# A Mamba block with a gated feed-forward: a ring of five for the B and C rows, a first unit by halves, and a last unit summed in PSUM

**Profile.** How to read it: one execution, slowest core, us unless ns; L and a number is a source line. 1 busy time by engine, 2 the same in 40 slices (tenths; PEclk the granted TensorE clock), 3 DMA queues, 4 the chain that set the end, 5 groups by cost and what they waited for, 6 DMA issues and landing times.

```text
span 892.7 us, 9275 instructions
## 1 busy us (share of the span) xinstructions
PE 831.3 (93%) x2462; PEld 397.6 (45%) x2462; DVE 870.4 (97%) x920; ACT 719.3 (81%) x1233; POOL 843.9 (95%) x416
## 2 busy tenths in 40 slices
PE   8989989999999999999999999999999999988996
PEld 5434434453444445344343444445344453433543
DVE  6999999999999999999999999999999999999997
ACT  5887868878888887888788888887888788877786
POOL 2999999999999999999999999999999999999994
PEclk9999999999999999999999999999999999998999
DMA  4645456464555565655565655565564555555521
GB/s 130 221 153 191 144 154 201 143 206 151 188 180 166 178 191 165 197 170 179 164 195 166 197 172 165 181 187 175 182 176 162 169 171 166 166 179 162 180 70 36
DMA packets 58965, 150.16 MB, mean 168 GB/s; under 512 B 5498, under 2 KB 22946, under 8 KB 58914
## 3 DMA queue, kind: packets, MB, share of 16 engines
q1 hardware_dynamic: 54098, 143.78, 49.8%
q0 software_dynamic: 3168, 5.77, 3.6%
q10 hardware_dynamic: 1648, 0.03, 0.1%
HBM read 138.55 MB, written 5.24 MB: 161 GB/s over the span
## 4 chain that ended last, share of the span: by engine, by line
DVE 36%; issue 20%; ACT 14%; POOL 11%; PE 10%; DMA 7%; DVEq 0%; POOLq 0%; ACTq 0%; SPq 0%
DVE h L927 24%; POOL prod L425 7%; DVE dbu L820 7%; DMA bc<-bc_scratch 6%; PE y_acc L1103 5%; ACT da L737 3%; PE misc L1189 3%; POOL dbu L436 3%; ACT hn L544 2%; DVE bn L810 2%; ACT L560 2%; ACT dt L513 2%; ACT xz L685 1%; DVE yg L831 1%; ACT L564 1%
## 5 line engine op out<-in xcount | busy, mean ns | idle before, releaser
L425 POOL TENSOR_TENSOR prod<-h,bc 128x1024 f32<-128x1024 f32 x253 | 598.8, 2433 | 29.5 <-DVE h L927 29.5
L927 DVE TENSOR_TENSOR_SCAN h<-da,dbu 128x512 f32<-128x512 f32 x512 | 593.3, 1202 | 7.2 <-ACT da L737 5.3
L1103 PE MATMUL y_acc<-prod,ident 128*128 128x512 f32 x1020 | 481.3, 602 | 24.8 <-POOL prod L425 24.7
L737 ACT ACTIVATE da<-dt,neg_a 128x512 f32<-128x512 f32 x512 | 348.2, 686 | 145.4 <-DVE h L927 144.0
L1103 PEld LDWEIGHTS y_acc<-prod,ident 128*128 128x128 f32 x1020 | 184.8, 191 | 261.0 <-issue 175.5
L820 DVE TENSOR_TENSOR dbu<-dtu_ps,bc 128x1024 f32<-128x1024 f32 x178 | 213.4, 1200 | 3.2 <-DMA bc<-bc_scratch 2.9
L436 POOL TENSOR_TENSOR dbu<-dtu,bc 128x1024 f32<-128x1024 f32 x76 | 184.4, 2427 | 0.0
L1189 PE MATMUL misc<-hT,tap_wT 128*128 128x512 f32 (+1 forms) x240 | 115.9, 597 | 6.4 <-ACT hT L513 4.6
L1189 PEld LDWEIGHTS misc<-hT,tap_wT 128*128 128x128 f32 x240 | 44.4, 190 | 67.7 <-issue 49.3
L1142 PE MATMUL misc<-xz,xp_wT 128*128 128x512 f32 x60 | 29.7, 617 | 11.3 <-ACT gates L693 11.0
L444 POOL TENSOR_TENSOR dtu<-dt,xz 128x1024 f32<-128x1024 f32 x15 | 35.5, 2364 | 0.0
(11 more groups left out here) (194 smaller groups left out, 739.7 us busy)
## 6 DMA issues: line engine op xcount, KB each, us to landing
bc<-bc_scratch SPq DMA_DIRECT2D x127, 1024.0 KB, 5.4
xr<-in_L_attn_x SPq DMA_DIRECT2D x16, 256.0 KB, 3.0
out<-o SPq DMA_DIRECT2D x15, 256.0 KB, 2.3
x<-xr POOLq DMA_DIRECT2D x11, 256.0 KB, 7.3
o<-x POOLq DMA_DIRECT2D x11, 256.0 KB, 7.4
bc_scratch<-low SPq DMA_DIRECT2D x16, 64.0 KB, 4.9
bc<-bc_scratch SPq DMA_DIRECT2D x1, 512.0 KB, 3.9
h<-in_L_attn_in_proj_w SPq DMA_DIRECT2D x2, 128.0 KB, 3.7
```

Source lines behind the costliest of these rows:

```text
L425: nc.gpsimd.tensor_tensor(prod[:, t % PROD_RING], h[:, t % H_RING], c_row(t), ALU.mult).then_inc(prod_made, 1)
L737: nc.scalar.activation(da[:, half], dt[:, u % 2, half], ACT.Exp, scale=neg_a[:, half, s:s + 1]).then_inc(da_made, 1)
L927: nc.vector.tensor_tensor_scan(h[:, t % H_RING, half], da[:, half], dbu[:, t % DBU_RING, half], 0.0, ALU.mult, ALU.add).then_inc(scanned, 1)
L1103: last = nc.tensor.matmul(y_acc[:, half], ident[:], prod[:, t % PROD_RING, half], start=False, stop=(s == S - 1 or (t, half) == (STEPS - 2 ...
```

**Old kernel.**

| | before |
|---|---|
| time, median of 3 | 894.67 us (894.3 to 894.93) |
| profiled execution, its own time | 894.63 us |
| its span | 892.7 us |
| VectorE busy | 870.4 us (97%) |
| GpSimd busy | 843.9 us (95%) |
| TensorE busy | 831.3 us (93%) |
| ScalarE busy | 719.3 us (81%) |
| granted TensorE clock, mean | 0.994 |
| load of `bc`, issue to landing | 5.4 us median, x127 |

**Task.**

```python
def _selective_scan(u, dt, A, Bm, Cm, D):
    dA = jnp.exp(dt[..., None] * A)
    dBu = (dt * u)[..., None] * Bm[:, :, None, :]
    def combine(e1, e2):
        a1, b1 = e1
        a2, b2 = e2
        return (a2 * a1, a2 * b1 + b2)
    _, h = jax.lax.associative_scan(combine, (dA, dBu), axis=1)
    y = jnp.einsum('blds,bls->bld', h, Cm)
    return y + u * D

def _mamba(x, in_proj_w, conv_w, conv_b, x_proj_w, dt_proj_w, dt_proj_b, A_log, D, out_proj_w):
    xz = jnp.einsum('bld,ed->ble', x, in_proj_w)
    xin, z = jnp.split(xz, 2, axis=-1)
    xc = jax.nn.silu(_causal_depthwise_conv(xin, conv_w, conv_b))
    dbl = jnp.einsum('bld,ed->ble', xc, x_proj_w)
    dt, Bm, Cm = jnp.split(dbl, [DT_RANK, DT_RANK + D_STATE], axis=-1)
    dt = jax.nn.softplus(jnp.einsum('blr,dr->bld', dt, dt_proj_w) + dt_proj_b)
    A = -jnp.exp(A_log)
    y = _selective_scan(xc, dt, A, Bm, Cm, D)
    y = y * jax.nn.silu(z)
    return jnp.einsum('bld,ed->ble', y, out_proj_w)

# attention-like part (with its own layernorm, gamma and beta, and residual):
#   attn(x) = x + _mamba(_layernorm(x) * ... , ...)
# feed-forward part:
#   x_prev = x shifted by one row; xr, xk = mixes of x and x_prev by mu_r, mu_k
#   ffn(x) = sigmoid(xr @ W_r.T) * (square(relu(xk @ W_k.T)) @ W_v.T)
x = x + _layernorm(attn(_layernorm(x)))
x = x + _layernorm(ffn(_layernorm(x)))
```

**Patch.**

- `BC_RING` goes from 4 to 5 slots, and a group of rows is loaded 8 instead of 6 states ahead in the program of the DMA queue. The wait on `prod_made` moves with the ring.
- First unit: the four transposes of `hn` go to two banks, and ScalarE makes `first_hT` by halves, each released by its two transposes; the matmul into `dtu_ps[:, 1]` is split in the same way and comes ahead of the turns of the small weights. VectorE makes `low` by halves, and the matmuls of `dt` are split in the same way. The copy of `tap_wT` goes from VectorE to ScalarE.
- Last unit: `xs` (x scaled by the first layernorm) is made for it on ScalarE in the loop (step 253), as for the other units, and TensorE adds it to the output projection in PSUM. VectorE then takes the statistics straight from PSUM, and the four operations that made `v` are gone.
- The subtraction of the mean in the last unit is one operation per pair of tiles with the mean broadcast (after the projection), and one for all four tiles (after the feed-forward), instead of one operation for each tile.

```diff
--- before.py
+++ after.py
@@ -32,7 +32,8 @@
 H_RING = 5
 DBU_RING = 5
 PROD_RING = 4
-BC_RING = 4
+BC_RING = 5
+ROWS_AHEAD = 8
 PER_GROUP = 2
 X_RING = 6
 STAT_RING = 6
@@ -94,7 +95,7 @@
                               "silu", "dtu")} | {"hn": 2, "bn_front": 3, "log_var": 2, "rstd": 2}
 
 
-AFTER = {"x_scale": LAST, "v_out": LAST, "take_o": KEPT[0], "bn_out": KEPT[0], "o_scale": KEPT[0], "out_add": KEPT[0], "out_store": KEPT[0]} | {
+AFTER = {"v_out": LAST, "take_o": KEPT[0], "bn_out": KEPT[0], "o_scale": KEPT[0], "out_add": KEPT[0], "out_store": KEPT[0]} | {
     name: LAST for name in ("gate_y", "outproj", "take_v", "bn_attn", "x1_scale", "x1_add", "bn_mid", "f_scale", "back_tr",
                             "ft", "key", "key_out", "key_sq", "gate", "tanh", "value")}
 PLACED = WEIGHTS | {("value_out", 250, 1): KEPT[0], ("value_out", 254, 0): KEPT[1]}
@@ -263,7 +264,7 @@
         kept_o, kept_n13, kept_n14, kept_out = sem("kept_o"), sem("kept_n13"), sem("kept_n14"), sem("kept_out")
         kept_stats, kept_ln, kept_rstd, kept_shifted, last_sum = (sem("kept_stats"), sem("kept_ln"), sem("kept_rstd"),
                                                                   sem("kept_shifted"), sem("last_sum"))
-        last_y, last_yg, last_attn, last_v, last_c = sem("last_y"), sem("last_yg"), sem("last_attn"), sem("last_v"), sem("last_c")
+        last_y, last_yg, last_attn, last_c = sem("last_y"), sem("last_yg"), sem("last_attn"), sem("last_c")
         last_x1, last_f, last_tr, last_ft = sem("last_x1"), sem("last_f"), sem("last_tr"), sem("last_ft")
         last_scaled, last_mixed = sem("last_scaled"), sem("last_mixed")
         last_key, last_relu, last_key_sq, last_gate = sem("last_key"), sem("last_relu"), sem("last_key_sq"), sem("last_gate")
@@ -362,10 +363,10 @@
                     if u > 0:
                         sp.wait_ge(drained[bank_of("xproj", u)], count_of("xproj", u))
                     else:
-                        sp.wait_ge(first_low, 1)
+                        sp.wait_ge(first_low, 2)
                     sp.dma_start(scratch[u].rearrange("k s l -> (k s) l"),
                                  low[RANK:RANK + 2 * S, :]).then_inc(bc_stored[u % 2], 16)
-                first = t + 6
+                first = t + ROWS_AHEAD
                 if first % PER_GROUP == 0 and 0 <= first < STEPS:
                     g, u, s = first // PER_GROUP, first // S, first % S
                     sp.wait_ge(bc_stored[u % 2], 16 * (u // 2 + 1))
@@ -705,9 +706,12 @@
             act.wait_ge(a_in, 16)
             nc.scalar.activation(neg_a[:], a_log[:], ACT.Exp).then_inc(a_made, 1)
             act.wait_ge(w_front_in, 3 * 16)
-            act.wait_ge(first_tr, 1)
-            nc.scalar.activation(first_hT[:], dtu_ps[:, 0], ACT.Identity, bias=gamma_beta[:, 1:2],
-                                 scale=gamma_beta[:, 0:1]).then_inc(first_ht, 1)
+            for part in range(2):
+                act.wait_ge(first_tr, part + 1)
+                nc.scalar.activation(first_hT[:, 2 * part * P:2 * (part + 1) * P], (misc[1] if part else dtu_ps[:, 0])[:, 0:2 * P],
+                                     ACT.Identity, bias=gamma_beta[:, 1:2], scale=gamma_beta[:, 0:1]).then_inc(first_ht, 1)
+            act.wait_ge(taps_turned, 1)
+            nc.scalar.activation(tap_wT[:, 0], da[:, 0].rearrange("p (k d) -> p k d", d=P), ACT.Identity).then_inc(taps_kept, 1)
             log_var(1)
             rstd(1)
             nc.scalar.preload_act_table_set(SILU_TANH_SET)
@@ -873,8 +877,6 @@
             x_ready(dve, 1)
             dve.wait_ge(first_hn, TILES)
             statistics(xr[:, 1], 12, bn_front, 1)
-            dve.wait_ge(taps_turned, 1)
-            nc.vector.tensor_copy(tap_wT[:, 0], da[:, 0].rearrange("p (k d) -> p k d", d=P)).then_inc(taps_kept, 1)
             dve.wait_ge(first_in, 1)
             nc.vector.tensor_scalar(xz[:, 0, 0, 1], dtu_ps[:, 1], conv_taps[:, 1, TAPS - 1:TAPS], None,
                                     ALU.mult).then_inc(first_conv1, 1)
@@ -892,11 +894,13 @@
             dve.wait_ge(w_small_in, 4 * 16)
             nc.vector.tensor_scalar(one_minus_mu[:], mix_mu[:], -1.0, 1.0, ALU.mult, ALU.add).then_inc(mu_made, 1)
             dve.wait_ge(first_xproj, 1)
-            nc.vector.tensor_copy(low[:], misc[1][:]).then_inc(first_low, 1)
+            for part in range(2):
+                cols = slice(2 * part * P, 2 * (part + 1) * P)
+                nc.vector.tensor_copy(low[:, cols], misc[1][:, cols]).then_inc(first_low, 1)
             dve.wait_ge(in_z_turned, 1)
             nc.vector.tensor_copy(z_wT[:], y_acc[:, 0, P:3 * P].rearrange("p (k d) -> p k d", d=P)).then_inc(in_z_kept, 1)
             dve.wait_ge(shift_made, 2)
-            dve.wait_ge(first_tr, 1)
+            dve.wait_ge(first_tr, 2)
             for j in range(TILES):
                 made = nc.vector.tensor_scalar(hn[:, j], xr[:, 1, j], r[:, 1, 12 + j:13 + j], shift[:, 1, 12 + j:13 + j],
                                                ALU.mult, ALU.add)
@@ -954,23 +958,18 @@
             kept_statistics(4, KEPT[0])
             kept_statistics(5, KEPT[0]).then_inc(kept_stats, 1)
             dve.wait_ge(x1_scaled, u)
-            dve.wait_ge(rstd_made, u + 1)
-            for j in range(TILES):
-                dve.wait_ge(last_attn, j + 1)
-                nc.vector.scalar_tensor_tensor(out=v[:, j, :], in0=xr[:, u % X_RING, j, :],
-                                               scalar=r[:, u % STAT_RING, 16 + j:17 + j],
-                                               in1=(da if j < 2 else dtu_ps)[:, j % 2, 0:P], op0=ALU.mult,
-                                               op1=ALU.add).then_inc(last_v, 1)
-                if j % 2 == 1:
-                    dve.wait_ge(last_v, j + 1)
-                    late_statistics(v, 0, j // 2)
-            dve.wait_ge(late_stats, 2)
-            for j in range(TILES):
-                nc.vector.tensor_scalar(v[:, j, :], v[:, j, :], late_mean[:, j:j + 1], None, ALU.subtract).then_inc(last_c, 1)
+            attn = lambda part: (dtu_ps if part else da)[:, :, 0:P]
+            middle = lambda first, count: late_mean[:, first:first + count].unsqueeze(2).to_broadcast([P, count, P])
+            for part in range(2):
+                dve.wait_ge(last_attn, 2 * part + 2)
+                nc.vector.bn_stats(late_bn[:, part, :], attn(part).rearrange("p j d -> p d j")).then_inc(late_stats, 1)
+            for part in range(2):
+                dve.wait_ge(late_stats, part + 1)
+                nc.vector.tensor_tensor(v[:, 2 * part:2 * part + 2], attn(part), middle(2 * part, 2), ALU.subtract).then_inc(last_c, 1)
             dve.wait_ge(late_rstd, 1)
             sum_ready(dve, out_made, u - X1_RING)
             for j in range(TILES):
-                dve.wait_ge(last_c, j + 1)
+                dve.wait_ge(last_c, j // 2 + 1)
                 nc.vector.scalar_tensor_tensor(out=x1[:, ring, j], in0=v[:, j, :], scalar=late_r[:, j:j + 1],
                                                in1=xr[:, u % X_RING, j, :], op0=ALU.mult, op1=ALU.add).then_inc(last_x1, 1)
                 if j % 2 == 1:
@@ -1006,12 +1005,10 @@
                 dve.wait_ge(last_o, part + 1)
                 late_statistics(v, 4, part)
             dve.wait_ge(late_stats, 7)
-            for j in range(TILES):
-                nc.vector.tensor_scalar(v[:, j, :], v[:, j, :], late_mean[:, 16 + j:17 + j], None,
-                                        ALU.subtract).then_inc(last_c, 1)
+            nc.vector.tensor_tensor(v[:], v[:], middle(16, TILES), ALU.subtract).then_inc(last_c, 1)
             dve.wait_ge(late_rstd, 4)
             for j in range(TILES):
-                dve.wait_ge(last_c, TILES + j + 1)
+                dve.wait_ge(last_c, 3)
                 last = nc.vector.scalar_tensor_tensor(out=v[:, j, :], in0=v[:, j, :], scalar=late_r[:, 16 + j:17 + j],
                                                       in1=x1[:, ring, j], op0=ALU.mult, op1=ALU.add)
                 if j % 2 == 1:
@@ -1033,26 +1030,29 @@
 
             def first_turn(j):
                 pe.wait_ge(first_hn, j + 1)
-                return turn(dtu_ps[:, 0, j * P:(j + 1) * P], hn[:, j, :])
+                return turn((misc[1] if j // 2 else dtu_ps[:, 0])[:, j % 2 * P:(j % 2 + 1) * P], hn[:, j, :])
 
             pe.wait_ge(in_x_in, 16)
             turn(y_acc[:, 0, 0:P], in_w[:, 1, :]).then_inc(in_x_turned, 1)
             diagonal_tap(0)
             first_turn(0)
             diagonal_tap(1)
-            first_turn(1)
+            first_turn(1).then_inc(first_tr, 1)
             diagonal_tap(2)
             first_turn(2)
             first_turn(3).then_inc(first_tr, 1)
             diagonal_tap(3).then_inc(taps_turned, 1)
+            pe.wait_ge(in_x_kept, 1)
+            for part in range(2):
+                pe.wait_ge(first_ht, part + 1)
+                cols = slice(2 * part * P, 2 * (part + 1) * P)
```

(25 more changed lines are left out.)

**After the run.** The edit saved 0.58% of the run time.

The changed kernel takes 889.93 us (889.4 to 890.38, four runs) against 894.8 us beside it (894.3 to 896.39): a ratio of 0.9942, 95% interval 0.9925 to 0.996. It is faster by about 5 us.

The account below looks back on a forecast made before the run. VectorE was taken to bound the loop (busy 870.4 of 892.7 us), chains through all engines the two ends. 2.4 + 0.9 + 0.8 + 0.7 - 0.1 = 4.7 us, so 894.67 becomes 890.0 us, between 888.4 and 892.6 us.

Parts of the forecast that it names:

- The ring: In the loop: a fifth slot removes VectorE's waits for rows, 2.4 us of 2.9 us gained, the rest perhaps passing on.
- The first unit by halves: At the start: overlapping halves of the first hT give 0.5 us, low-rank rows in halves about 0.35 us; together 0.9 us.
- v summed in PSUM: At the end: the operations that made v go, gaining 0.8 us of 1.2 us, as VectorE waits for each pair's second tile.
- One subtraction instead of four: At the end: the subtraction of 1.45 us becomes one operation of about 0.7 us, saving 0.7 us.
- The new scaling on ScalarE: Four operations of about 0.41 us fall into a 1.55 us gap before `da` and cost 0.1 us.
- The danger that I named: More queued loads delay stores or loads: 0.5 us lost at each of 15 unit boundaries, about 899.9 us; slower: 0.06.

**Why the total was right and four of its terms were not.**

The main cause of the gain is the fifth slot of the ring for the B and C rows. VectorE bounds the loop, and before it stood in waits for rows whose load could not start until GpSimd had freed a slot: 2.9 us in the five waits that the profile lists. With the ring of five alone the loop took 846.5 us instead of 850.0 us and the kernel 890.95 us instead of 895.44 us (ratio 0.9956, 0.9941 to 0.997), and no such wait was left. With the ring alone put back to four in the changed kernel, waits of 1.9 us came back and the loop took 850.0 us instead of 847.1 us. The end behind the loop gives another 1.2 us, and the earlier start 0.4 us.

How much of the time is the ring's depends on what it is added to. Of the kernels measured side by side, the one before took 895.44 us, the ring of five alone 890.95 us, the new first and last unit alone 891.79 us, and both together, with the loads placed as before, 889.2 us. The ring is worth 4.5 us alone and 2.6 us on top of the two ends; the ends are worth 3.65 us alone and 1.75 us on top of the ring. The ring is the larger part either way. Why the two do not add up was not found.

The forecast was a gain of 4.7 us and a time of 890.0 us; the measured time is 889.93 us. That this came so close is luck: four terms were off and their misses cancelled.

- **The ring, forecast at 2.4 us: 3.5 us, and the term that was too small is the 2.9 us it started from.** I took the list of waits as the whole cost and took off 0.5 us for what would pass to other engines. The deduction was right: one scan that had stood 0.11 us waited 0.66 us for `da` with the ring of five alone. But eight operations had waited for rows, not five, the other three for 0.31 us in all, and each wait costs some 0.08 us more than its idle time, since VectorE's next operation otherwise starts 0.08 us before the one in front of it ends (a `dbu` of 1.20 us is followed 1.12 us later). From start to start the eight waits cost 3.85 us; less the 0.55 us that passed on, and with 0.2 us from small differences, that is the 3.5 us. Waits for rows also differ from one trace to another with the same four slots: the longest, 1.47 us, was 0.24 us at the same operation in the changed kernel with the ring put back. Why is open.
- **Where it comes from.** That the loads also stand earlier in the queue's program has no part once there are five slots: with five slots and the old place of six states ahead there were no waits either, and the kernel took 889.2 us. In the trace before, the load behind the longest wait starts 0.06 us after the end of GpSimd's `prod` that frees its slot.
- **The first unit by halves, forecast at 0.9 us: about 0.4 us of it reached the end.** The first scan did start 1.10 us sooner, but at VectorE's first gating of y (the product that ends a unit's scan work), some 60 us later, the lead was 0.36 us. I had not followed the lead into the loop. Behind an idle stretch of TensorE of 2.3 us the granted clock fell to half, 1.2 of 2.4 GHz, at about 50 us (0.58 in the mean of 50 to 54 us), four matmuls took 3.50 us instead of 1.88 us, and the work queued behind them (convolution of unit 2, its evacuation by ScalarE, `da`) made VectorE wait 1.5 us instead of 1.0 us at 72 us. That the clock is what takes the lead shows in six traces: in the three with the half clock there the lead fell between these two places from 1.10 to 0.36, from 0.93 to 0.19 and from 0.89 to 0.15 us; in the three with the full clock it stayed, 0.13 to 0.10, 0.27 to 0.25 and 0.68 to 0.67 us. The last of these is the kernel in which two added matmuls fill the idle stretch.
- **Why the clock fell is not shown.** The idle stretch of 2.26 us stands in the kernel before, too, and in the one with the ring of five alone, and there the clock stayed at 1.00. It also stayed up in one kernel with the new start and the stretch left open, so the one execution with the stretch filled does not prove that filling it helps. Near 800 us the clock fell in five of the seven traces, the one before among them. The mean granted clock of executions of the kernel before ranges from 0.994 to 0.999, so one trace of each kernel does not tell what the kernel does from what the execution does. The Trainium skill, TensorE: Matmul & The Clock Gate, section What's actually happening, says that a gate sets this clock to 1.2 or 2.4 GHz by how busy TensorE has been recently, and that its timing does not start anew with the kernel. The traces agree with the second part: TensorE's first matmuls start at 1.5 us in each of the seven, but the trace's record of the clock, which opens with the full clock, begins at 4.92 us in the earliest and 7.64 us in the latest.
- **The lead at the first scan is itself uncertain, and this same start of the clock goes with it.** With the same instructions ahead of the loop the first scan started at 19.82, 19.99, 20.03, 20.24 and 20.65 us in five kernels, and the record of the full clock begins, in the same order, at 5.56, 5.58, 5.89, 6.57 and 7.64 us. In the last, a pair of matmuls for the taps took 0.63 us until 7.4 us and 0.39 us from 7.75 us on; in the first, 0.39 us from 5.65 us on. The clock of 1.00 that the profile prints for these first microseconds is no record of a full clock; that TensorE ran at half until its record begins is inferred from the matmuls' lengths. With the old start the first scan came at 20.92 and 20.79 us. Of the 1.10 us between the first of each, 0.23 us are only an earlier landing of the first load (VectorE's first statistics at 4.03 instead of 4.26 us).
- **v summed in PSUM, forecast at 0.8 us: 1.3 us.** From the last `prod` operations to the first operation on f, VectorE needed 10.19 us before and 8.88 us after. That is the whole gain behind the loop, 1.19 us, and a little more. I had deducted 0.4 us from 1.2 us for waiting until both tiles of a pair are there; that wait grew by 0.12 us (0.38 to 0.50 us).
- **One subtraction instead of four, forecast at 0.7 us: nothing.** I read the 1.45 us of the four as work that one operation would halve. But the first of them took 0.86 us because it started while GpSimd's last addition was running, and ended 0.08 us behind it; the other three took 0.27 us each. With one dummy matmul less in the changed kernel, the single operation starts beside GpSimd again, 6.83 us behind the first operation on f as it was before (6.84 us), and takes 1.34 us. To the start of the next operation that is 1.45 us, against 1.37 us for the four. In the changed kernel it took 0.69 us only because it started 0.64 us later, when GpSimd was done.
- **What made it start later is what I left out beside this chain:** TensorE's dummy matmuls, which compute nothing that is used, six of them in 5.32 us. They ended 0.25 us before f was ready and now end later than it, so that ScalarE waited 1.10 us for the transposes instead of 0.46 us. These 0.64 us and the 0.57 us that the subtraction then saved (0.80 us to the next operation instead of 1.37 us) nearly cancel: from the first operation on f to the last additions VectorE needed 8.21 us before, 8.28 us after, and 8.28 us with one dummy less (20.60 us behind the loop against 20.64 us). The Trainium skill, GPSIMD Engine Reference, section Specifications, says that GpSimd's SBUF interfaces are shared with VectorE, and contended by VectorE's instructions in a 2-port perf mode or with two SBUF inputs. The trace agrees with it: the single subtraction has two SBUF inputs and took 0.69 us alone and 1.34 us when its first 0.79 us fell beside GpSimd. That it is this port and nothing else that holds it was not tested.
- **The new scaling on ScalarE, forecast to cost 0.1 us: right within that.** Its four operations took 1.26 us in a gap of 1.55 us, and ScalarE still waited 0.35 us for VectorE behind them.
- **The danger that I named, a queue held up at the unit boundaries, did not come.** No wait for `bc` is left, and the waits for `da` rose by 1.2 us in all: 0.6 us at 72 us, behind the slow matmuls, and 0.6 us at 182 us, where a wait for rows had stood next to it.

The sum by stretches of the profiled executions: 1.10 us to the first scan, 2.81 us in the loop (the ring's 3.5 us less the 0.7 us that the clock took back), and 1.19 us behind it, 5.1 us in all, against a forecast of 4.7 us.

**What to carry to other kernels.**

A slot more in a ring is worth what the waits cost from start to start, which here was more than the idle time that the profile listed, less what passes to the next engine. A group of operations that looks slow may be one operation held up by another engine: look at the shortest and the longest of the group, not at its sum, before pricing a merger. A gain in a chain between engines must be followed to the next thing that ends there: dummy matmuls, another engine's work beside it, or a stretch in which TensorE's clock is at half can each take it back. To compare two traces, cut both at the same operation of every unit; the lead then shows in steps where it was won and lost. And one trace of each kernel does not tell the kernel's share from the execution's.

**What the runs showed of the hardware.**

- An idle stretch of TensorE of 2.26 us, the same in six kernels, was followed by a granted clock of 0.57 or 0.58 over four microseconds in three of them and of 1.00 in the other three. At the lower level four matmuls took 3.50 us instead of 1.88 us.
- The small matmuls of TensorE ahead of the first unit took longer in one execution than in another with the same instructions (a pair for the taps 0.63 us against 0.39 us) until the trace's record of the full clock began, at 7.64 us against 5.56 us. It moved the first scan by 0.8 us.
- One `tensor_tensor` of 128x512 float32 from SBUF to SBUF took 0.69 us alone and 1.34 us when it started 0.79 us before the end of a `tensor_tensor` of GpSimd. A `tensor_scalar` of 128x128 took 0.27 us alone and 0.86 us when it started 0.78 us before that end.
- Of VectorE's operations in the loop, the next starts about 0.08 us before the one in front of it ends (1.20 us long, 1.12 us from start to start), so that a wait costs that much more than its idle time.
